# Retention and gated FFN on eight cores: down weights staged by half, projection slots written back earlier, a value group between the first transposes

### Which function is being tuned?

```python
B, T, C, H, D, FF = 32, 2048, 1024, 16, 64, 3072
xn = layernorm(x)                                   # x [32, 2048, 1024] f32
q, k, v = xn @ wq.T, xn @ wk.T, xn @ wv.T           # 16 heads of 64
scores = einsum('bhid,bhjd->bhij', q, k) * gamma_h ** (i - j)   # for i >= j, else 0
y = einsum('bhij,bhjd->bhid', scores, v)
y = (y - mean) * rsqrt(var + 1e-5)                  # over time and the 64 of a head
attn = (y * gn_w + gn_b) @ wo.T
ffn = (silu(xn @ (wg/127).T) * (xn @ (wu/127).T)) @ (wd/127).T  # weights int32
out = x + attn + ffn
```

### What was edited?

- The second half of the down and output units (8 of 16) is cast from HBM to HBM into `s_w`, in GpSimd's queue right behind the gate-up units, and loaded by SyncE in every chunk. The first half still goes through slots in the first two chunks and is written back in the second.
- The 12 q, k, v slots are written to `s_w` by SyncE, when all gate-up units are staged and before gate-up unit 2 of the first chunk is loaded; their second cast, in the third and fourth chunks, is gone. A slot that held one is loaded again only after its group of four is written.
- The staging copies have `max_dma_last_dim` 2048 in place of 4096.
- At the start TensorE computes value group 0 between the third and the fourth x tile's transposes and groups 2, 4, 6 behind the fourth; VectorE evicts them in that order.
- The memset of `W` covers 64 of each 320 columns. `qdec` is loaded ahead of unit 5, not 2, and the x tiles 4 to 7 one unit later.

```diff
--- before.py
+++ after.py
@@ -26,7 +26,7 @@
 GN_EPS = 1e-5
 INV127 = 1.0 / 127.0
 
-X0_BEFORE_UNIT = {4: 4, 6: 5, 8: 6, 10: 7}
+X0_BEFORE_UNIT = {5: 4, 7: 5, 9: 6, 11: 7}
 X0_BEFORE_GU = {0: 8, 1: 9, 2: 10, 3: 11, 8: 12, 9: 13, 10: 14, 11: 15}
 
 
@@ -38,6 +38,10 @@
     return {0: (0,), 1: (1,), 2: (2,), 3: (3,)}.get(k, ())
 
 
+
+
+
+FIRST_ORDER = (("XT", 0), ("XT", 1), ("XT", 2), ("V", 0), ("XT", 3), ("V", 1), ("V", 2), ("V", 3))
 
 
 def make_consts():
@@ -83,8 +87,9 @@
 
 def value_order(n):
 
+
     if n == 0:
-        return (0, 2, 4, 6, 1, 3, 5, 7)
+        return (1, 3, 5, 7)
     return range(0 if n % NCH == 0 else 6, 8)
 
 
@@ -110,9 +115,12 @@
         table[key] = Group(len(table), bank, evicted[by], freed[bank])
         freed[bank] = (by, evicted[by])
 
-    for mt in range(4):
-        for half in range(2):
-            put(("XT", 0, mt, half), 0, "av"[half])
+    for kind, mt in FIRST_ORDER:
+        if kind == "XT":
+            put(("XT", 0, mt, 0), 0, "a")
+            put(("XT", 0, mt, 1), 0, "v")
+        else:
+            put(("V", 0, 2 * mt), 0, "v")
     for s in range(NSEQ):
         for c in range(NCH):
             n = NCH * s + c
@@ -216,11 +224,11 @@
 
 
         d_c0, d_c1, d_c2, d_qdec = sem("d_c0"), sem("d_c1"), sem("d_c2"), sem("d_qdec")
-        d_qkv, d_fin = sem("d_qkv"), sem("d_fin")
+        d_qkv, d_fin = [sem(f"d_qkv{i}") for i in range(NA // 4)], sem("d_fin")
         d_x0 = [sem(f"d_x0_{i}") for i in range(6)]
         d_first = [sem(f"d_first{i}") for i in range(NA)]
         d_ring = [sem(f"d_ring{i}") for i in range(R)]
-        d_cast = [sem(f"d_cast{i}") for i in range(ND)]
+        d_cast = [sem(f"d_cast{i}") for i in range(ND // 2)]
         d_gu = [sem(f"d_gu{i}") for i in range(6)]
         d_dn = [sem(f"d_dn{i}") for i in range(4)]
         d_xl = [sem(f"d_xl{i}") for i in range(2)]
@@ -258,7 +266,7 @@
         def cast_into_slot(u):
 
             r = u - NA
-            return 0 <= r < 2 * PER_CHUNK and r % PER_CHUNK >= NGU
+            return 0 <= r < 2 * PER_CHUNK and NGU <= r % PER_CHUNK < NGU + ND // 2
 
         def arrived(e, u):
 
@@ -282,14 +290,16 @@
                 e.wait_ge(p_grp, table[("V", NCH * s + 3, 7)].index + 1)
             elif r < NA:
                 e.wait_ge(p_grp, table[("K", NCH * s + 3, r - 4)].index + 1)
-            else:
+            if s == 0 and r < NA:
+                e.wait_ge(d_qkv[r // 4], 64)
+            if r >= NA:
                 n, f = NCH * s + (r - NA) // PER_CHUNK, (r - NA) % PER_CHUNK
                 if f < NGU:
                     e.wait_ge(p_grp, table[("U", n, f)].index + 1)
                 else:
                     ch, j = (f - NGU) // 8, (f - NGU) % 8
                     e.wait_ge(p_d, half_done(n, ch) + (4 * j + 4 if j < 7 else 35))
-                    if n == 1:
+                    if cast_into_slot(u) and n == 1:
                         e.wait_ge(d_dn[(f - NGU) // 4], 64)
 
         def xn_tile(n, kc, a, b):
@@ -321,13 +331,17 @@
 
             for s in range(NSEQ):
                 if s > 0:
-                    if s == 1:
-                        e.wait_ge(d_qkv, 16 * NA)
                     for a in range(NA):
                         load(unit_a(s, a), a)
                 for c in range(NCH):
                     n = NCH * s + c
                     for f in range(NGU):
+                        if n == 0 and f == R - NA:
+                            e.wait_ge(d_gu[NGU // 4 - 1], 64)
+                            for a in range(NA):
+                                arrived(e, a)
+                                e.dma_start(out=s_w[a], in_=ring[a][:]).then_inc(
+                                    d_qkv[a // 4], 16)
                         if n == 0 and f % 4 == 0:
                             e.wait_ge(d_gu[f // 4], 64)
                         load(unit_gu(n, f), NA + f)
@@ -344,12 +358,12 @@
                                 ).then_inc(d_xr[mt], 16)
                     for f in range(ND):
                         u = unit_d(n, 0, f)
-                        if n == 1:
+                        if cast_into_slot(u) and n == 1:
                             arrived(e, u)
                             e.dma_start(out=s_w[NA + NGU + f], in_=ring[u % R][:]).then_inc(
                                 d_dn[f // 4], 16)
-                        elif n > 1:
-                            if n == 2 and f % 4 == 0:
+                        elif not cast_into_slot(u):
+                            if n == (2 if f < ND // 2 else 0) and f % 4 == 0:
                                 e.wait_ge(d_dn[f // 4], 64)
                             load(u, NA + NGU + f)
             n = NSEQ * NCH - 1
@@ -379,29 +393,29 @@
             for a in range(NA):
                 if a in X0_BEFORE_UNIT:
                     load_x0(X0_BEFORE_UNIT[a])
-                if a == 2:
+                if a == 5:
                     e.dma_start(out=qdec[:], in_=dram["qdec"]).then_inc(d_qdec, 16)
                 e.dma_start(out=ring[a][:], in_=dram["w_a"][a]).then_inc(d_first[a], 16)
             for f in range(NGU):
                 if f in X0_BEFORE_GU:
                     load_x0(X0_BEFORE_GU[f])
                 e.dma_start(out=s_w[NA + f], in_=dram["w_gu"][f],
-                            max_dma_last_dim=4096).then_inc(d_gu[f // 4], 16)
+                            max_dma_last_dim=2048).then_inc(d_gu[f // 4], 16)
+            def down_source(f):
+                ch, j = f // 8, f % 8
+                return dram["w_dn"][6 * ch + j] if j < 6 else dram["w_o"][2 * ch + j - 6]
+
+            for f in range(ND // 2, ND):
+                e.dma_start(out=s_w[NA + NGU + f], in_=down_source(f),
+                            max_dma_last_dim=2048).then_inc(d_dn[f // 4], 16)
             for n in range(NSEQ * NCH - 1):
                 s, c = n // NCH, n % NCH
                 if n < 2:
-                    for f in range(ND):
-                        u, ch, j = unit_d(n, 0, f), f // 8, f % 8
+                    for f in range(ND // 2):
+                        u = unit_d(n, 0, f)
                         released(e, u - R)
-                        e.dma_start(
-                            out=ring[u % R][:],
-                            in_=dram["w_dn"][6 * ch + j] if j < 6 else dram["w_o"][2 * ch + j - 6],
-                        ).then_inc(d_cast[f], 16)
-                elif n < 4:
-                    for i in range(6):
-                        a = 6 * (n - 2) + i
-                        e.wait_ge(p_grp, table[("U", n, 3 * i + 2)].index + 1)
-                        e.dma_start(out=s_w[a], in_=dram["w_a"][a]).then_inc(d_qkv, 16)
+                        e.dma_start(out=ring[u % R][:], in_=down_source(f)).then_inc(
+                            d_cast[f], 16)
                 for mt in range(4):
                     e.wait_ge(v_o, 8 * n + 5 + mt)
                     e.dma_start(
@@ -585,10 +599,12 @@
                     mm.then_inc(p_d, 1)
 
             e.wait_ge(d_c0, 16 * 2)
-            for mt in range(4):
-                turn_x(0, mt, 0)
-                turn_x(0, mt, 1)
-            e.wait_ge(v_zero, 1)
+            for kind, mt in FIRST_ORDER:
+                if kind == "XT":
+                    turn_x(0, mt, 0)
+                    turn_x(0, mt, 1)
+                else:
+                    values(0, 2 * mt)
             for s in range(NSEQ):
                 for c in range(NCH):
                     n = NCH * s + c
@@ -931,7 +947,7 @@
                     xs = xr[mt][:, 512 * ch:512 * (ch + 1)]
                     e.tensor_add(xs, pb[banks[mt]][:], xs).then_inc(v_o, 1)
 
-            e.memset(W[:], 0.0)
+            e.memset(W[:].rearrange("p (k w) -> p k w", k=NPAIR)[:, :, 0:64], 0.0)
             e.memset(Sb[:], 0.0).then_inc(v_zero, 1)
             e.wait_ge(v_zero, 1)
             for t in range(5):
@@ -939,10 +955,14 @@
                     ln_stats(t)
                 if t > 0:
                     ln_scale(t - 1)
-                if t > 1:
+                if 1 < t:
                     evict_x(t - 2)
+            e.wait_ge(d_c1, 16 * 3)
+            evict_v(0, 0)
             evict_x(3)
-            e.wait_ge(d_c1, 16 * 3)
+            evict_v(0, 2)
+            evict_v(0, 4)
+            evict_v(0, 6)
             for s in range(NSEQ):
                 for c in range(NCH):
                     n = NCH * s + c
```

### What did one profiled run look like?

One profiled execution on the slowest core, in us unless ns is written; L12 is line 12 of the kernel. 1 busy time (PEld: TensorE's weight loads), 2 busy tenths in 40 slices (PEclk: granted clock), 3 DMA queues, 4 the chain that ended last, 5 costly groups with the idle time before them and its releaser, 6 DMA issues.

```text
span 3088.2 us, 47661 instructions; the slowest of 8 cores (3070.8 to 3088.2 us)
## 1 busy us (share of the span) xinstructions
PE 3048.8 (99%) x17160; PEld 1424.4 (46%) x17160; DVE 1043.9 (34%) x2190; ACT 685.0 (22%) x1122; POOL 85.0 (3%) x164
## 2 busy tenths in 40 slices
PE   7999999899999999999999999999999999999999
PEld 3454444444454444444444544444444444444444
DVE  6664222222366322221246632212125662111121
ACT  4453111111133311111213321112112331011010
POOL 2100010000000000000000000000000000000000
PEclk9999999999999999999999999999999999999999
DMA  9966989989513566758640457576762145656562
GB/s 190 140 118 160 198 223 265 232 238 228 156 20 84 170 191 208 221 183 247 176 118 18 107 173 223 182 246 177 222 183 70 25 122 181 206 152 209 151 206 87
DMA packets 240607, 517.63 MB, mean 168 GB/s; under 512 B 118560, under 2 KB 118704, under 8 KB 240192
## 3 DMA queue, kind: packets, MB, share of 16 engines
q1 hardware_dynamic: 106128, 381.84, 39.7%
q0 software_dynamic: 24432, 82.40, 13.6%
q10 hardware_dynamic: 109824, 50.35, 8.4%
HBM read 489.35 MB, written 60.82 MB: 178 GB/s over the span
## 4 chain that ended last, share of the span: by engine, by line
PE 96%; DMA 2%; DVE 1%; issue 1%; SPq 0%; ACT 0%; ACTq 0%; DVEq 0%; POOLq 0%
PE pb L539 41%; PE pb L562 28%; PE pb L457 14%; PE pb L445 7%; DMA sb_ring<-s_w 1%; PE pb L492 1%; PE pb L510 1%; PE pb L523 1%; PE pb L476 1%; PE pb L582 1%; SPq L340 0%; ACTq L700 0%; PE pb L426 0%; DMA sb_h<-sb_h 0%; PE pb L465 0%
## 5 line engine op out<-in xcount | busy, mean ns | idle before, releaser
L539 PE MATMUL pb<-sb_xnT,sb_ring 128*128 128x512 bf16 x6144 | 1333.0, 379 | 8.0 <-DMA sb_ring<-s_w 8.0
L539 PEld LDWEIGHTS pb<-sb_xnT,sb_ring 128*128 128x128 bf16 x6144 | 600.1, 98 | 730.7 <-issue 10.4
L562 PE MATMUL pb<-sb_ring,sb_h 128*128 128x512 bf16 x2976 | 647.4, 379 | 0.0
L873 DVE SCALAR_TENSOR_TENSOR sb_h<-pb,sb_silu 128x512 bf16<-128x512 f32 x384 | 265.7, 692 | 982.9 <-PE pb L539 946.1
L730 ACT ACTIVATE sb_silu<-pb 128x512 bf16<-128x512 f32 x384 | 229.3, 597 | 1178.7 <-PE pb L539 1178.3
L457 PE MATMUL pb<-sb_xnT,sb_ring 128*128 128x512 bf16 x2048 | 467.1, 380 | 0.0
L562 PEld LDWEIGHTS pb<-sb_ring,sb_h 128*128 128x128 bf16 x2976 | 291.2, 98 | 351.1
L457 PEld LDWEIGHTS pb<-sb_xnT,sb_ring 128*128 128x128 bf16 x2048 | 191.7, 98 | 221.6 <-issue 1.8
L932 DVE TENSOR_TENSOR sb_xr<-pb,sb_xr 128x512 f32<-128x512 f32 x128 | 79.8, 684 | 486.2 <-PE pb L562 462.4
L445 PE MATMUL pb<-sb_ring,sb_xnT 128*128 128x512 bf16 x1024 | 232.6, 382 | 0.0
L562 PE MATMUL pb<-sb_ring,sb_yT 128*128 128x512 bf16 x992 | 219.2, 379 | 0.0
(11 more groups left out here) (70 smaller groups left out, 904.5 us busy)
## 6 DMA issues: line engine op xcount, KB each, us to landing
sb_ring<-s_w SPq DMA_DIRECT2D x644, 512.0 KB, 4.0
sb_xr<-x SPq DMA_DIRECT2D x64, 512.0 KB, 6.7
out<-sb_xr POOLq DMA_DIRECT2D x60, 512.0 KB, 6.6
sb_xl<-x ACTq DMA_DIRECT2D x48, 512.0 KB, 5.6
s_w<-w_gu POOLq DMA_DIRECT2D x24, 512.0 KB, 49.5
sb_ring<-w_dn POOLq DMA_DIRECT2D x24, 512.0 KB, 6.9
s_w<-sb_ring SPq DMA_DIRECT2D x16, 512.0 KB, 11.4
sb_ring<-w_a POOLq DMA_DIRECT2D x12, 512.0 KB, 27.7
```

Of the source, the lines that this page charges most:

```text
L539: mm = e.matmul(out[:], ring[u % R][:, o + 128 * kc:o + 128 * (kc + 1)], xn_tile(n, kc, 0, 512), start=kc == 0, stop=kc == 7)
L562: mm = e.matmul(pb[banks[mt]][:], rows[:, 128 * mt:128 * (mt + 1)], ring[u % R][:, 512 * (kk % 4):512 * (kk % 4 + 1)], start=kk == 0, stop ...
L873: e.scalar_tensor_tensor(h[:, 512 * fm:512 * (fm + 1)], pb[g.bank][:], INV127 * INV127, silu2[:, 512 * (fm % 2):512 * (fm % 2 + 1)], ALU.m ...
```

### How fast was the old version?

| what | before |
|---|---|
| time, median of 3 runs | 3091.31 us (3087.04 to 3186.36) |
| the profiled execution: time, span | 3089.78 us, 3088.2 us |
| spans of the 8 cores | 3070.8, 3088.2, 3087.9, 3071.6, 3086.2, 3077.9, 3073.9, 3083.0 us |
| TensorE matmul busy | 3048.8 us (99%) |
| VectorE, ScalarE, GpSimd busy | 1043.9, 685.0, 85.0 us |
| bytes moved by DMA | 517.63 MB, mean 168 GB/s |

### What was expected?

TensorE was taken as the bound, busy 3048.8 of 3088.2 us, with only its idle time to gain. The sum was 3091 - 1 - 11, and a few us back for a late slot: 3080 us, range 3067 to 3112.

### Did it help?

The edit cost 0.58% of the run time.

The change made the kernel slower: the ratio to the kernel before is 1.0058 (95% interval 1.0040 to 1.0076), some 18 us. The median of all six runs is 3125.43 us (3106.14 to 3619.98), but three of them were disturbed by a lower granted clock on one die or both; the other three took 3106.14, 3106.26 and 3107.32 us (core 3 in each 3104.5 to 3104.7), beside 3087.04 to 3091.31 us before.

What follows compares the result with a forecast made beforehand.

Steps and rivals of the forecast that it cites:

- Start: Before the first transposes: one value group (8 matmuls, 3.0 us) moved ahead of the last fills about 1.4 of 4.3 us.
- The wait of a gate-up pair near 590 us goes: Full DMA stretch around 560 us: moving stagings and write-backs out removes the 8.0 us gate-up wait, with some 3 us of clock.
- Time of a half packet: GpSimd's staging queue: a half packet takes 165 ns against 273 whole, so staging takes 127 us, not 105, ending near 213 us.
- That just fits: After staging: 12 slots written in about 33 us beside the down weights, before the third gate-up pair starts at 255.6 us.
- Idle time without a releaser "stays": In a full DMA stretch: the unexplained 5 us of TensorE idle time stays in some core.
- The strongest other side: Half packets take 273 ns: staging ends near 297 us, third pair waits some 75 us, kernel about 3150 us; slower given 0.05.

### Why was the prediction wrong?

The prediction was 3080 us, 11 us faster; the kernel became 0.58% slower, at 3106 us. That lies inside the stated range, 3067 to 3112, but on the other side of the kernel before. Both gains that were counted on came; what failed is the price of the two new things. The main cause is a slower first sequence, between 100 and 290 us: on the slowest core the fourth gate-up pair starts 28.4 us later than on the slowest core before. It has two parts.

First, the halved limit of the staging copies (`max_dma_last_dim` 2048 for 4096, packets of 1.0 KB for 1.9). Put into the kernel before as the only change it costs 0.35%, and put back in the changed kernel it gives 1.0058 / 1.0027, 0.31%: some 10 us either way. It shows as TensorE's idle time without a releaser (no semaphore in the profile explains its end) while the DMA engines are full: 5.1 us per core in the mean before and 9.5 with the limit alone, 17.4 us on the core that ended last in the changed kernel. In that time TensorE waits for its own instructions: all 124 such idle times over 0.8 us, in eight kernels, end 0.7 to 2.0 us after 16 KB of instructions have landed. Behind the staging of the kernel before (200 to 262 us, where the DMA engines of its slowest core were 38% busy) such a load landed 3.4 us in the median and at most 5.6 us after TensorE had entered the block of 256 records ahead. While the staging ran it was about 9 to 10 us in the median of each kernel, at most 13 to 16 us with packets of 1.9 KB and 19 to 22 us with smaller ones; half of the blocks take TensorE no more than 12.6 us. Why smaller packets make the latest loads later still, no run shows. Nor is the idle time shown to be all of the 0.35%: on the slowest core of that kernel another 9.4 us went on waits for keys turned by DMA, long after the staging.

Second, the late reload of the slots. On the slowest core the third gate-up pair waits 12.1 us for a slot that must first be written back. It takes both new streams: with the limit at 4096 the pair waits 4.6 to 14.3 us on all eight cores (ratio 1.0027), and not at all on any core once either the write-back (0.9969, 0.9928 to 1.0011) or the down staging beside it (0.9981) is taken away. The differences are 0.58% and 0.46%, some 14 to 18 us, and 12.9 and 12.6 us in the mean span of the eight cores.

With the limit at 2048 the two parts do not add up on the slowest core: without the write-back the ratio was still 1.0050 (1.0029 to 1.0071), since the slowest core was then one with 20.6 us of the idle time of the first part. In the mean span the write-back counts there too: without it the kernel is 5.2 us above the kernel before, with it 13.7 (held against one run of the kernel before).

Step by step:

- **Start, about 1.4 us gained by filling a gap between the first transposes: right.** One gap of 1.36 us is gone, and the first query projection starts 1.2 us earlier.
- **The wait of a gate-up pair near 590 us goes, 8 us and some clock: right for what the profile shows.** No core of the changed kernel has it, and between the fourth pair and the third chunk's contraction 9.5 us are won. But it was no fixed cost: four of the eight cores before had none of it, and with the limit alone changed, where that stretch is as before, it was 3.6 us at most.
- **Time of a half packet, an estimate of 165 ns: right.** It measured 170 ns. The staging was put at 213 us and ended at 202 to 210 us on seven cores and 236 us on the eighth, which is the slowest. Why that core lags is not known.
- **"That just fits": wrong.** The prediction gave 33 us for writing the 12 slots beside the down units, counted the reload behind it as nothing and put about 1 us into its sum for a late slot. On the slowest core the first four slots took 27.5 us, and the load of the pair, behind the other eight writes in SyncE's queue, took a further 18.9 us to land: 46.4 us from the start of the write-back, which itself began 23 us late there. That late start is not what broke the step: seven cores began earlier than forecast, and three of them still waited 7.7 to 11.3 us. What broke it is the rate beside GpSimd's casting queue: with the limit at 4096 SyncE's copies ran at 102 GB/s on core 1 against 326 without the down staging, and the first four slots took 25.8 us against 13.7.
- **Idle time without a releaser "stays": wrong.** It was taken as 5 us of bad luck in one core and given no price for the change. It grows with the smaller packets, from 5.1 to 9.5 us per core in the mean with the limit alone, and as the slowest of eight cores sets the time, a core with much of it counts: 17.4 us in the changed kernel, 20.6 without the write-back.
- **The waits' price.** Behind the two longest waits TensorE ran for a while at a lower granted clock (0.79 and 0.83 in the stretches that hold them, so part of the time on the lower of its two levels, 1.2 GHz). 6.0 of the 28.4 us by which the fourth pair was late are left for this, by subtraction.
- **The strongest other side**, that staging ends near 297 us, the third pair waits 75 us and the kernel takes 3150 us if a half packet takes as long as a whole one, was named at the right place but with the wrong driver: a half packet did not take as long, and the wait also came with whole packets.

Left open: why smaller packets delay the latest instruction loads, and why waits for keys turned by DMA, at the start of the later sequences (near 990, 1740 and 2500 us) and at most 1.0 us on a core before, reach 12.5 us on a core of the changed kernel, 9.4 us on the slowest core with the limit alone, and 8.9 and 10.5 us on the slowest cores at limit 4096 without the write-back and without the down staging. No run took these apart.

### What carries over to other kernels?

An empty stretch of the DMA engines is a budget for one stream: add up the engine time of every queue that will run in it, and put the reload that the next stage needs into the sum, before two streams are moved there. TensorE's instructions came over the same engines here, and idle time without a releaser, at whole multiples of 256 records, was a wait for them. In this kernel staging copies were better left with long packets: a limit of half the size cost 0.35% by itself. With eight cores the slowest one counts, so an irregular idle time has to be entered with its worst core; to compare variants, the mean span of the cores shows differences that the slowest core hides.

### What did the runs show of the hardware that was not expected?

- While GpSimd's queue kept the DMA engines full, TensorE stood idle for up to 9.8 us at a time until 16 KB of its instructions had landed; the sum between 30 and 260 us was 2.2 to 5.1 us per core in the mean with staging packets of 1.9 KB and 8.7 to 11.8 with packets of 1.0 KB and below.
- A staging packet from HBM to HBM with a cast took 287 ns for 1.9 KB, 165 ns for 1.0 KB and 97 ns for 0.5 KB on the same core number in the same stretch: nearly, not wholly, in proportion to its size.
- Beside the casting queue, with the engines' time split 55.8% to 52.1%, SyncE's copies ran at 102 GB/s instead of 326.
- Eight matmuls that take 1.90 us took 3.59 us right behind an idle time of 6.4 us, in a stretch with a granted clock of 0.79.
